# Attention and a mixture of experts on one core: maxima over two PSUM banks at a time, and small products in the exponentials' ring

## The chip, the core and the metric

The kernel runs on one core of a Trainium2 chip. Five instruction streams work side by side: TensorE (PE) multiplies matrices and writes to PSUM, VectorE (DVE) and ScalarE (ACT) read PSUM and compute elementwise or along a row, GpSimd (POOL) works on SBUF, and SyncE (SP) issues DMAs. Each stream runs in order and waits on semaphores. PSUM has eight banks, each of 128 partitions by 512 fp32 numbers. The metric is the time of one execution on the device in microseconds.

## The reference

Eight sequences of 512 tokens with 128 features go through one attention layer with 16 heads of size 8, a residual and a layer norm, then a mixture of 16 experts (top 8) with a shared expert, a residual and a layer norm. The change lies in attention alone:

```
result = embeddings @ w_qkv                       # (8, 512, 384)
q, k, v = ...                                     # (8, 16 heads, 512, 8) each
scores = einsum('bnqd,bnkd->bnqk', q, k) / sqrt(128)
probs = softmax(scores, axis=-1)
ctx = einsum('bnqk,bnkd->bnqd', probs, v)
x = layernorm(x + ctx)
x = layernorm(x + ffn(x))
```

## The kernel before

Attention runs batch by batch: a first batch, a loop over six, a last batch. A batch has four units of four heads, and a unit has 16 tiles (four heads by four tiles of 128 tokens), 64 in all. Each tile's scores are computed twice. Once as queries by keys ("query-side", line 1001, `score_q`): VectorE takes the maximum of every row out of PSUM (line 921, `take_maximum`), and nothing else is done with these scores. The maxima of a unit are turned by a small product (line 1045, `turn_maxima`), copied by ScalarE (`shift_raw`), split by POOL into a high and a low part, and sent by SP into two extra rows of the queries (`spread_shift`). The second time the scores are computed as keys by queries ("key-side", line 1008, `score_k`), with these rows among the inputs, so that the maximum is already subtracted; ScalarE exponentiates them (line 875) into `probs`. The query side runs two units ahead of the key side (`AHEAD`).

Each group of four exponentiated tiles is then weighted with the values (line 1021, `weigh_values`), four products of 32 columns that add into the bank `ps_sum`. I call this a weighted sum. Among the scores stand further products on TensorE: the projections of the next batch's queries and keys (two, line 1049), of its values (line 1057), the turning of two heads' summed contexts (line 340, `turn_context`, twice a batch) and the turned maxima (four). Each result is copied out of PSUM by ScalarE: `qk_raw`, `v_stage`, `context_raw`, `shift_raw`.

The order on TensorE is written out by hand: it issues query-side score i + 32 and key-side score i in turn, and tables of numbers say behind which score i the others stand. `WEIGH_AFTER` holds the 16 weighted sums, `QK_AFTER` and `V_AFTER` the projections, `CONTEXT_AFTER` and `MAX_AFTER` the others. In the loop the 21 long products (weighted sums, projections, context turns) come behind every third score.

PSUM's banks: `ps_k` has three for key-side scores, used in turn (`SCORE_SLOT`; a score waits until the exponential of the bank's last user is done). Four more (`ps_bank` and `ps_turned`) are shared in turn by query-side scores and all the small products (`bank_uses`, `wait_bank`). The eighth is `ps_sum`. In the last batch query-side scores end half-way, key-side scores from `TAIL` on use five banks, and two small products of which nothing is read (`keep_busy`) stand where the projections were.

After the last batch comes the feed-forward stage, with lines from 1170 on, which the change does not touch.

Of the kernel before, what the change touches and what calls it, by code (L numbers as in the profile page):

```python
# [28 lines left out]
P = 128  # L29
# [15 lines left out]
TURN = 56  # L45
SCORE_SLOT = [i % 3 if i < TURN else (TURN - i) % 3 for i in range(SCORES)]

BANKS = 4
# [4 lines left out]
LAST_SLOT = [SCORE_SLOT[i] if i < TAIL else (i - TAIL) % TAIL_SLOTS for i in range(SCORES)]  # L53

WINDOW = 3
# [12 lines left out]
def bank_uses():  # L71


    uses = []
    for i in range(SCORES):
        uses.append(("q", i))
# [4 lines left out]
        if i == X1_AFTER:  # L81
            uses.append(("x1", 0))
        if i in CONTEXT_AFTER:
            uses.append(("context", CONTEXT_AFTER.index(i)))
        if i == GATE_AFTER:
            uses.append(("gate", 0))
        if i == COMBINE_AFTER:
            uses.append(("combine", 0))
        if i in MAX_AFTER:
            uses.append(("max", MAX_AFTER.index(i)))  # L90
    assert len(uses) % BANKS == 0
# [3 lines left out]
USES = bank_uses()  # L95
BANK = {use: n % BANKS for n, use in enumerate(USES)}


def used_in(use, first, last, ahead=False):
    what, n = use  # L100
    if ahead:
        return what == "q" and n >= SCORES - UNIT * AHEAD
    if what in ("x1", "gate", "combine"):
        return last
    if what in ("qk", "v"):
        return not last
    if what == "q":
        return not last or n < UNIT * AHEAD
    if what == "max":
        return not last or n < GROUPS - 1  # L110
    return not (first and n == 0)


def bank_user_before(use, first, last, ahead=False):

    n = USES.index(use) - BANKS
    while n >= 0 and not used_in(USES[n], first, last, ahead):
        n -= BANKS
    if n >= 0:
        return USES[n], 0  # L120
    if ahead:
        return None
    n += len(USES)
    while not used_in(USES[n], False, False, first):
        n -= BANKS
    return USES[n], 1


# [15 lines left out]


def slot_user_before(i, last):

    slots = LAST_SLOT if last else SCORE_SLOT
    j = i - 1
    while (slots if j >= 0 else SCORE_SLOT)[j % SCORES] != slots[i]:  # L150
        j -= 1
    return j
# [136 lines left out]
class ContextState:  # L289


    def __init__(self, nc, ctx):
# [4 lines left out]
        self.ps_bank = [ctx.enter_context(nc.psum_tensor(f"ps_bank{i}", [P, SEQ], F32)) for i in range(BANKS - 1)]  # L297
        self.ps_k = [ctx.enter_context(nc.psum_tensor(f"ps_k{i}", [P, SEQ], F32)) for i in range(3)]
        self.ps_turned = ctx.enter_context(nc.psum_tensor("ps_turned", [P, SEQ], F32))
# [232 lines left out]
def attention(nc, whole, r, c, f, stream, nets_high, nets_low, nets_down, downs_high, downs_low, ident, x_tiles, xT,  # L532
              w_qkv, w_unit, w_nets, w_downs, gate_wT, expert_bias, q_rows, k_rows):
    with ExitStack() as ctx:
# [29 lines left out]
        ps_bank = c.ps_bank + [c.ps_turned]  # L564
# [3 lines left out]
        def bank(*use):  # L568
            return ps_bank[BANK[use]]
# [6 lines left out]
        def small_bank(last, *use):  # L576
            return ps_bank[LAST_BANK[use]] if last else bank(*use)
# [3 lines left out]
        def score_slot(i, last):  # L581
            return ps_tail[LAST_SLOT[i]] if last else ps_k[SCORE_SLOT[i]]
# [247 lines left out]
        def scalar(act):  # L830
# [35 lines left out]
            def body(b, first=False, last=False):  # L866
                for g in range(GROUPS):
                    u = GROUPS * b + g
                    for t in range(TILES):
                        for h in range(GROUP):  # L870
# [6 lines left out]
                            if i == 2 and not first:  # L877
                                copy_context(2 * b - 1, 1, False)
                            if i == 35:
                                copy_context(2 * b, 0, first)  # L880
                            if i == QK_AFTER[0] and not last:
                                stage_qk(b + 1, 0, bank("qk", 0))
                            if i == QK_AFTER[1] and not last:
                                stage_qk(b + 1, 1, bank("qk", 1))
                            if i == V_AFTER and not last:
                                stage_v(b + 1, bank("v", 0), False)
                            if i == max_after(g, last):
                                stage_shift(u + 1, small_bank(last and g == 2, "max", g))
                            if i == CONTEXT_AFTER[0] and not first:
# [645 lines left out]
```

## Time and profile before

| | |
|---|---|
| three runs, median (lowest to highest) | 691.33 us (689.03 to 692.84) |
| the profiled execution's span | 690.9 us |
| PE busy | 670.3 us, 97% |
| DVE busy | 577.2 us, 84% |
| ACT busy | 450.8 us, 65% |
| POOL busy | 359.9 us, 52% |

The span runs from the first to the last instruction of one profiled execution. The first 30 us load and project, attention then runs to about 371 us, and the feed-forward stage takes the rest. In the trace's timelines a row gives the start, the duration, the engine, the line and operation, the tile written and the tiles read, the number of instructions merged into the row, and in brackets the idle time before it and who ended it. Product records overlap: TensorE starts a product before the one before it has drained, so its cost is read from start to start.

### The profile page before, as it was taken

The numbers are of one execution on the slowest core, as the hardware profiler recorded it, in microseconds if no ns is written. First come the engines' busy times: TensorE is split into PE (matmuls) and PEld (weight loads), VectorE is DVE, ScalarE is ACT, GpSimd is POOL, SyncE is SP. The second block draws the span as 40 slices with busy tenths as digits, with TensorE's granted clock in tenths as the row PEclk, the third lists the DMA queues.
The fourth block names the chain that finished last, engine by engine and source line by source line (L and its number), as shares of the span: only waits on it lengthen the run. The fifth ranks groups of instructions, "written<-read, shape, count | busy, mean of one in ns | idle before, by whom it ended". The sixth has DMA issues, their size and how long they took to land.

```text
span 690.9 us, 13789 instructions
## 1 busy us (share of the span) xinstructions
PE 670.3 (97%) x3632; PEld 373.6 (54%) x3632; DVE 577.2 (84%) x1109; ACT 450.8 (65%) x860; POOL 359.9 (52%) x405
## 2 busy tenths in 40 slices
PE   7899999999999999999999999999999999999995
PEld 3333343443433443334335777777777777777773
DVE  7979999999999999999954777978788797978564
ACT  2277888888889898888897545445454545445431
POOL 3042533526335253344335867766766867766673
PEclk8579999999999999999999999999999999999998
DMA  5344242423324142251305041140606032150601
GB/s 166 105 155 139 93 157 67 142 69 102 114 84 133 61 137 79 84 161 32 113 3 225 21 197 50 56 205 0 260 0 259 1 144 116 37 222 0 261 0 31
DMA packets 33368, 73.98 MB, mean 107 GB/s; under 512 B 3616, under 2 KB 13088, under 8 KB 29120
## 3 DMA queue, kind: packets, MB, share of 16 engines
q1 hardware_dynamic: 32528, 71.46, 29.5%
q0 software_dynamic: 816, 2.23, 1.1%
q8 instruction: 11, 0.18, 0.1%
q14 instruction: 13, 0.11, 0.1%
HBM read 57.69 MB, written 15.47 MB: 106 GB/s over the span
## 4 chain that ended last, share of the span: by engine, by line
PE 84%; DVE 9%; issue 2%; POOL 2%; ACT 2%; DVEq 0%; POOLq 0%; ACTq 0%
PE ps_sum L1021 16%; PE ps_bank L1001 11%; PE ps_bank L1420 10%; PE ps_k L1454 9%; DVE maxima L921 8%; PE ps_k L1420 7%; PE ps_bank L1417 5%; PE ps_k L1008 5%; PE ps_k L1417 4%; PE ps_turned L1001 4%; PE ps_k L1450 2%; PE ps_k L1447 2%; PE ps_k L1448 2%; PE ps_turned L1049 1%; PE ps_bank L1049 1%
## 5 line engine op out<-in xcount | busy, mean ns | idle before, releaser
L875 ACT ACTIVATE probs<-ps_k 128x512 f32<-128x512 f32 x500 | 265.6, 604 | 46.1 <-PE ps_k L1008 43.3
L921 DVE TENSOR_REDUCE maxima<-ps_bank 128x1 f32<-128x512 f32 x384 | 245.5, 682 | 19.5 <-PE ps_bank L1001 13.1
L1262 POOL TENSOR_TENSOR hidden<-gated,weights 128x512 f32<-128x512 f32 x128 | 188.3, 1488 | 92.7 <-DVE gated L1371 82.3
L1008 PE MATMUL ps_k<-q_aug,k_aug 32*128 32x512 f32 x500 | 161.7, 491 | 0.6
L1001 PE MATMUL ps_bank<-k_aug,q_aug 32*128 32x512 f32 x384 | 138.2, 499 | 6.2 <-DVE maxima L921 4.7
L1021 PE MATMUL ps_sum<-probs,v_ones 128*32 128x512 f32 x1024 | 138.2, 612 | 0.3 <-ACT probs L875 0.3
L1001 PEld LDWEIGHTS ps_bank<-k_aug,q_aug 32*128 32x128 f32 x384 | 57.3, 191 | 108.9 <-DVE maxima L921 84.2
L732 POOL TENSOR_TENSOR shift<-shift_raw,ones 16x128 fp32r<-16x128 f32 x31 | 13.9, 447 | 186.4 <-ACT shift_raw L840 186.4
L1307 ACT ACTIVATE silu<-ps_k 128x512 f32<-128x512 f32 x64 | 38.3, 598 | 80.8 <-PE ps_k L1420 80.6
L921 DVE TENSOR_REDUCE maxima<-ps_turned 128x1 f32<-128x512 f32 x128 | 86.9, 679 | 2.2 <-PE ps_bank L1001 1.9
L1371 DVE TENSOR_TENSOR gated<-silu,ps_bank 128x512 f32<-128x512 f32 x80 | 53.6, 683 | 30.2 <-PE ps_bank L1420 16.5
L1307 ACT ACTIVATE silu<-ps_bank 128x512 f32<-128x512 f32 x72 | 43.2, 600 | 51.8 <-PE ps_bank L1420 51.6
L1008 PEld LDWEIGHTS ps_k<-q_aug,k_aug 32*128 32x128 f32 x500 | 68.8, 185 | 14.3 <-ACT probs L875 8.0
L1353 DVE TENSOR_TENSOR hidden_low<-hidden,hidden_high 128x512 fp32r<-128x512 f32 x64 | 72.0, 1125 | 4.8 <-ACT hidden_high L1292 4.0
L1454 PE MATMUL ps_k<-hidden,nets_down 128*128 128x512 f32 x144 | 73.5, 591 | 0.0
L1417 PE MATMUL ps_k<-x1T_high,nets_low 128*128 128x512 f32 x112 | 64.6, 577 | 0.5 <-issue 0.5
L1001 PE MATMUL ps_turned<-k_aug,q_aug 32*128 32x512 f32 x128 | 63.6, 497 | 1.5 <-DVE maxima L921 0.7
L1417 PE MATMUL ps_bank<-x1T_high,nets_low 128*128 128x512 f32 x158 | 62.8, 398 | 0.4 <-ACT silu L1307 0.4
L1420 PE MATMUL ps_bank<-x1T_high,nets_high 128*128 128x512 f32 x158 | 61.6, 390 | 0.0
L1420 PE MATMUL ps_bank<-x1T_low,nets_high 128*128 128x512 f32 x158 | 60.9, 393 | 0.0
L1292 ACT CAST hidden_high<-hidden 128x512 fp32r<-128x512 f32 x64 | 39.4, 615 | 9.7 <-POOL hidden L1262 8.9
L1420 PE MATMUL ps_k<-x1T_low,nets_high 128*128 128x512 f32 x112 | 44.1, 394 | 0.0
(150 smaller groups left out, 939.9 us busy)
## 6 DMA issues: line engine op xcount, KB each, us to landing
weights<-combine_rows SPq DMA_DIRECT2D x32, 1024.0 KB, 7.8
k_aug<-k_rows SPq DMA_DIRECT2D x31, 256.0 KB, 2.6
q_aug<-q_rows SPq DMA_DIRECT2D x31, 256.0 KB, 3.0
q_rows<-qk_high SPq DMA_DIRECT2D x16, 256.0 KB, 2.9
k_rows<-qk_high SPq DMA_DIRECT2D x16, 256.0 KB, 3.1
net_raw<-w_nets POOLq DMA_DIRECT2D x17, 128.0 KB, 2.4
xT_sb<-xT SPq DMA_DIRECT2D x8, 256.0 KB, 2.9
q_rows<-qk_low SPq DMA_DIRECT2D x8, 256.0 KB, 3.0
```

The lines of the kernel that those rows point to most:

```text
L875: act.activation(probs[:, t, h, :], score_slot(i, last)[:], ACT.Exp, scale=ATT_SCALE).then_inc(exp_done, 1)
L921: dve.tensor_reduce(maxima[:, parity, TILES * h + t:TILES * h + t + 1], bank("q", (i - UNIT * AHEAD) % SCORES)[:], AX_X, ALU.max).then_inc ...
L1001: return pe.matmul(bank("q", (i - UNIT * AHEAD) % SCORES)[:], q_aug[rows, g, t * P:(t + 1) * P], k_aug[rows, g, :], start=True, stop=True) ...
L1008: return pe.matmul(score_slot(i, last)[:], k_aug[rows, g, t * P:(t + 1) * P], q_aug[rows, g, :], start=True, stop=True).then_inc(scores_k, 1)
L1021: last = pe.matmul(ps_ctx[32 * h:32 * (h + 1), :], v_ones[:, g, t, h, :], probs[:, t, h, :], start=opens, stop=closes)
L1262: pool.tensor_tensor(hidden[:, s % RING, :], gated[:, s % UP_RING, :], r.weights[:, e, :], ALU.mult).then_inc(hidden_done, 1)
L1307: act.activation(silu[:, s % UP_RING, :], ps_gate[s % 2][:], ACT.Silu).then_inc(silu_done, 1)
L1353: dve.tensor_tensor(hidden_low[:, j % SPLIT_RING, :], hidden[:, n % RING, :], hidden_high[:, j % SPLIT_RING, :].bitcast(F32), ALU.subtract ...
L1371: dve.tensor_tensor(dst, silu[:, s % UP_RING, :], ps_up[s % UP_RING][:], ALU.mult).then_inc(gated_done, 1)
L1417: pe.matmul(dst[:], nets_low[:, s, j, :], r.x1T_high[:], start=True, stop=False)
L1420: return pe.matmul(dst[:], nets_high[:, s, j, :], x[:], start=False, stop=stop)
L1454: pe.matmul(ps_y[:], nets_down[:, n, :], hidden[:, n % RING, :], start=n == 0, stop=n == LAST).then_inc(down_done, 1)
```

## The change

Query-side scores go out in pairs (`score_q_pair`): two scores into the two neighbouring banks of a `ps_pair`, with one semaphore step behind both, ahead of the two key-side scores of the same two positions. There are two pairs (four banks). VectorE takes the maxima of both banks with one instruction whose result has two columns (`take_maxima`). All small products of attention now use the three banks of `ps_k` in turn with the key-side scores (`ring_uses`, `wait_ring`), 73 uses a batch. The tables are new: all products stand behind odd scores. In the last batch weighted sums and contexts have tables of their own, and the dummy products are gone. `ps_turned` becomes the name of the last bank of the pairs.

```diff
-TURN = 56
-SCORE_SLOT = [i % 3 if i < TURN else (TURN - i) % 3 for i in range(SCORES)]
-BANKS = 4
+PAIRS = SCORES // 2
+PAIR_BANKS = 2
+RING_BANKS = 3
+TURN = 65
...
-WEIGH_AFTER = [11, 14, 20, 23, 26, 29, 32, 35, 41, 44, 47, 50, 56, 59, 62, SCORES + 2]
-MAX_AFTER = [5, 20, 38, 53]
+QK_AFTER = [7, 13]
+V_AFTER = 25
+MAX_AFTER = [5, 21, 35, 53]
 LAST_MAX_AFTER = 32
-QK_AFTER = [5, 8]
-V_AFTER = 17
-CONTEXT_AFTER = [38, 53]
+CONTEXT_AFTER = [33, 55]
+LAST_CONTEXT_AFTER = [38, 53]
+WEIGH_AFTER = [9, 15, 19, 23, 29, 31, 37, 39, 43, 45, 49, 51, 57, 61, 63, SCORES + 3]
+LAST_WEIGH_AFTER = [9, 15, 19, 23, 27, 31, 32, 35, 41, 44, 47, 50, 56, 59, 62, SCORES + 3]
...
+def ring_uses():
     uses = []
     for i in range(SCORES):
-        uses.append(("q", i))
+        uses.append(("k", i))
         if i in QK_AFTER:
             uses.append(("qk", QK_AFTER.index(i)))
...
+USES = ring_uses()
+SLOT = {use: n % RING_BANKS if n < TURN else (TURN - n) % RING_BANKS for n, use in enumerate(USES)}
...
-            def take_maximum(u, b, i, parity, wait_turned):
+            def take_maxima(u, b, i, parity, wait_turned):
...
-                dve.wait_ge(scores_q, SCORES * b + i + 1)
+                dve.wait_ge(scores_q, PAIRS * b + i // 2 + 1)
                 h, t = q_head_tile(i)
-                dve.tensor_reduce(maxima[:, parity, TILES * h + t:TILES * h + t + 1],
-                                  bank("q", (i - UNIT * AHEAD) % SCORES)[:],
+                at = TILES * h + t
+                dve.tensor_reduce(maxima[:, parity, at:at + TILES + 1:TILES], c.ps_pair[i // 2 % PAIR_BANKS][:],
                                   AX_X, ALU.max).then_inc(scores_q_used, 1)
...
+            def score_q_pair(i):
                 g = i // UNIT
+                for j in range(2):
+                    h, t = q_head_tile(i + j)
+                    rows = slice(h * ROWS, (h + 1) * ROWS)
+                    last = pe.matmul(c.ps_pair[i // 2 % PAIR_BANKS][:, j, :], q_aug[rows, g, t * P:(t + 1) * P],
+                                     k_aug[rows, g, :], start=True, stop=True)
+                last.then_inc(scores_q, 1)
...
+            def wait_ring(use, slot, b, first, last):
+                user = ring_user_before(use, slot, first, last)
...
+                if what == "k":
+                    pe.wait_ge(exp_done, SCORES * b + n + 1)
...
-                        if maxima_of_next:
+                        if maxima_of_next and i % 2 == 0:
...
-                            wait_bank(("q", i), b, first, last)
-                            score_q((i + UNIT * AHEAD) % SCORES)
+                            pe.wait_ge(scores_q_used, PAIRS * b + (i + UNIT * AHEAD) // 2 - PAIR_BANKS + 1)
+                            score_q_pair((i + UNIT * AHEAD) % SCORES)
...
+                        wait_score_slot(i, b, first, last)
                         score_k(i, last)
-                        if i in QK_AFTER:
+                        if i in QK_AFTER and not last:
                             part = QK_AFTER.index(i)
-                            wait_bank(("qk", part), b, first, last)
-                            if last:
-                                keep_busy(bank("qk", part))
-                            else:
-                                pe.wait_ge(xT_loaded, DMA * (b + 2))
-                                project_qk(part, bank("qk", part)).then_inc(qk_projected, 1)
+                            wait_ring(("qk", part), SLOT["qk", part], b, first, last)
+                            pe.wait_ge(xT_loaded, DMA * (b + 2))
+                            project_qk(part, ring("qk", part)).then_inc(qk_projected, 1)
```

TensorE's stream in the loop, from one weighted sum (`ps_sum`) to the next, before (line 1001 is a query-side, 1008 a key-side score; REGISTER_ALU rows compute a semaphore's target):

```order
L1021 MATMUL ps_sum<-probs,v_ones 32x512 x4
L1033 REGISTER_ALU
L1001 MATMUL ps_bank1<-k_aug,q_aug 128x512
L1008 MATMUL ps_k2<-q_aug,k_aug 128x512
L1033 REGISTER_ALU
L1001 MATMUL ps_bank2<-k_aug,q_aug 128x512
L1008 MATMUL ps_k1<-q_aug,k_aug 128x512
L1033 REGISTER_ALU
L1001 MATMUL ps_turned<-k_aug,q_aug 128x512
L1008 MATMUL ps_k0<-q_aug,k_aug 128x512
L1013 REGISTER_ALU
L1021 MATMUL ps_sum<-probs,v_ones 32x512 x4
```

The same engine after the change, near the end of the loop's body, ahead of the weighted sum behind score 61 (line 985 is a pair of query-side scores, 993 a key-side score, 1006 a weighted sum):

```order
L985 MATMUL ps_pair1<-k_aug,q_aug 128x512 x2
L993 MATMUL ps_k1<-q_aug,k_aug 128x512
L1018 REGISTER_ALU
L993 MATMUL ps_k0<-q_aug,k_aug 128x512
L1065 REGISTER_ALU
L985 MATMUL ps_pair0<-k_aug,q_aug 128x512 x2
L1018 REGISTER_ALU
L993 MATMUL ps_k2<-q_aug,k_aug 128x512
L1018 REGISTER_ALU
L993 MATMUL ps_k1<-q_aug,k_aug 128x512
L998 REGISTER_ALU
L1006 MATMUL ps_sum<-probs,v_ones 32x512 x4
```

Where three scores of each kind stood between two weighted sums, four stand here, and the fourth goes to the bank of the first, `ps_k1`; in other places two stand.

Around a context turn, TensorE before (the turned context goes to `ps_turned`, the turned maxima to `ps_bank0`):

```order
L1001 MATMUL ps_bank1<-k_aug,q_aug 128x512
L1008 MATMUL ps_k1<-q_aug,k_aug 128x512
L1033 REGISTER_ALU
L1001 MATMUL ps_bank2<-k_aug,q_aug 128x512
L1008 MATMUL ps_k2<-q_aug,k_aug 128x512
L1033 REGISTER_ALU
L340 MATMUL ps_turned<-ident,context_T 128x128 x4
L1033 REGISTER_ALU
L1044 ISA
L1045 MATMUL ps_bank0<-ident,maxima 16x128
```

After, from score 53 to the context turn behind 55:

```order
L993 MATMUL ps_k0<-q_aug,k_aug 128x512
L1018 REGISTER_ALU
L1040 ISA
L1041 MATMUL ps_k1<-ident,maxima 16x128
L1065 REGISTER_ALU
L985 MATMUL ps_pair1<-k_aug,q_aug 128x512 x2
L1018 REGISTER_ALU
L993 MATMUL ps_k2<-q_aug,k_aug 128x512
L1018 REGISTER_ALU
L993 MATMUL ps_k0<-q_aug,k_aug 128x512
L323 MATMUL ps_k1<-ident,context_T 128x128 x4
```

The turned maxima and the turned context now both take `ps_k1`, a bank of the ring that the exponentials read, and stand two scores apart.

## Rows read from the trace of the kernel before

**Rows 1.** Busy time by stage: us; PE, PEld, DVE, ACT, POOL; granted clock, DMA, GB/s.

```profile
110.00:155.00 45.00, 44.54 (x312) 18.37 (x308) 42.48 (x71) 39.08 (x82) 17.63 (x29) 1.00 0.31 95
155.00:200.00 45.00, 44.60 (x310) 17.64 (x312) 42.12 (x71) 38.82 (x79) 19.72 (x34) 1.00 0.30 95
```

**Rows 2.** Timeline of VectorE: start, us, engine, line, operation, tiles, count, idle before.

```profile
136.80 0.68 DVE L921 TENSOR_REDUCE maxima<-ps_turned 128x1 f32<-128x512 f32 x1
137.42 1.89 DVE L921 TENSOR_REDUCE maxima<-ps_bank 128x1 f32<-128x512 f32 x3
139.22 0.68 DVE L921 TENSOR_REDUCE maxima<-ps_turned 128x1 f32<-128x512 f32 x1
...
157.38 1.29 DVE L921 TENSOR_REDUCE maxima<-ps_bank 128x1 f32<-128x512 f32 x2 [0.54 <-PE ps_bank L1001]
```

**Rows 3.** Timeline of TensorE: six scores of each kind and two weighted sums.

```profile
134.93 0.49 PE L1001 MATMUL ps_bank<-k_aug,q_aug 32*128 32x512 f32 x1
...
136.89 0.49 PE L1001 MATMUL ps_bank<-k_aug,q_aug 32*128 32x512 f32 x1
...
136.90 0.72 PE L1008 MATMUL ps_k<-q_aug,k_aug 32*128 32x512 f32 x2
137.23 0.39 PE L1001 MATMUL ps_bank<-k_aug,q_aug 32*128 32x512 f32 x1
137.55 1.06 PE L1021 MATMUL ps_sum<-probs,v_ones 128*32 128x512 f32 x8
138.55 0.49 PE L1001 MATMUL ps_turned<-k_aug,q_aug 32*128 32x512 f32 x1
```

**Rows 4.** Timeline of ScalarE: six exponentials, and those at one batch's end.

```profile
137.45 3.23 ACT L875 ACTIVATE probs<-ps_k 128x512 f32<-128x512 f32 x6 [0.39 <-PE ps_k L1008]
...
161.03 2.09 ACT L875 ACTIVATE probs<-ps_k 128x512 f32<-128x512 f32 x4 [0.39 <-PE ps_k L1008]
```

**Rows 5.** Chain of waits in order of time: first query-key projection of two batches.

```profile
121.72 1.05 PE ps_bank L1049 x2
...
163.84 1.06 PE ps_bank L1049 x2
```

**Rows 6.** Groups by line: the reduction over 64 elements; count, busy us, mean ns.

```profile
L494 DVE TENSOR_REDUCE total<-picked 128x4 f32<-128x64 f32 x8 | 1.8, 220 | 0.6
```

**Rows 7.** Timeline of TensorE: the four scores between two weighted sums.

```profile
160.47 0.50 PE L1008 MATMUL ps_k<-q_aug,k_aug 32*128 32x512 f32 x1
...
161.68 0.50 PE L1008 MATMUL ps_k<-q_aug,k_aug 32*128 32x512 f32 x1
162.11 1.06 PE L1021 MATMUL ps_sum<-probs,v_ones 128*32 128x512 f32 x8
163.11 0.50 PE L1001 MATMUL ps_turned<-k_aug,q_aug 32*128 32x512 f32 x1
```

**Rows 8.** Timeline of POOL and SP: splitting, writing and reloading rows.

```profile
171.45 1.27 POOL L745 TENSOR_TENSOR qk_low<-qk_raw,qk_high 128x512 fp32r<-128x512 f32 x1
...
172.75 0.52 SPq L640 DMA_DIRECT2D k_rows<-qk_low  x1
...
175.97 0.32 SPq L629 DMA_DIRECT2D k_aug<-k_rows  x1
```

**Rows 9.** DMA issues: count, KB of one, median us from issue to landing.

```profile
q_aug<-q_rows SPq DMA_DIRECT2D x31, 256.0 KB, 3.0
```

**Rows 10.** Timeline of TensorE: first scores of the last batch, maxima product behind 32.

```profile
328.86 0.50 PE L1001 MATMUL ps_turned<-k_aug,q_aug 32*128 32x512 f32 x1
...
350.47 0.28 PE L1045 MATMUL ps_bank<-ident,maxima 128*16 128x128 f32 x1
```

**Rows 11.** Busy time by stage: the stretch from 60 to 65 us.

```profile
60.00:65.00 5.00, 5.00 (x36) 1.40 (x36) 3.60 (x7) 3.08 (x7) 3.06 (x6) 0.66 0.40 117
```

**Rows 12.** Timeline of TensorE around 60 us.

```profile
59.06 0.50 PE L1001 MATMUL ps_bank<-k_aug,q_aug 32*128 32x512 f32 x1 [0.32 <-DVE maxima L921]
...
60.10 1.94 PE L1021 MATMUL ps_sum<-probs,v_ones 128*32 128x512 f32 x8
```

More of the change, by code:

```diff
@@ L80, in bank_uses, with used_in, ring_user_before, context_after @@
             uses.append(("v", 0))
-        if i == X1_AFTER:
-            uses.append(("x1", 0))
         if i in CONTEXT_AFTER:
             uses.append(("context", CONTEXT_AFTER.index(i)))
[L85 to L88, printed above, removed]
         if i in MAX_AFTER:
             uses.append(("max", MAX_AFTER.index(i)))
-    assert len(uses) % BANKS == 0
+    assert len(uses) % RING_BANKS == 1 and TURN % RING_BANKS == 2
     return uses
-USES = bank_uses()
-BANK = {use: n % BANKS for n, use in enumerate(USES)}
-def used_in(use, first, last, ahead=False):
+USES = ring_uses()
+SLOT = {use: n % RING_BANKS if n < TURN else (TURN - n) % RING_BANKS for n, use in enumerate(USES)}
+def used_in(use, first, last):
     what, n = use
[L101 to L118, printed above, removed]
+    if last and what in ("qk", "v"):
+        return False
+    return not (first and use == ("context", 0))
+def ring_user_before(use, slot, first, last):
+    n = USES.index(use) - 1
+    while n >= 0 and not (SLOT[USES[n]] == slot and used_in(USES[n], first, last)):
+        n -= 1
     if n >= 0:
         return USES[n], 0
-    if ahead:
+    if first:
         return None
     n += len(USES)
-    while not used_in(USES[n], False, False, first):
-        n -= BANKS
+    while SLOT[USES[n]] != slot:
+        n -= 1
     return USES[n], 1
+def context_after(last):
+    return LAST_CONTEXT_AFTER if last else CONTEXT_AFTER
+def weigh_after(last):
+    return LAST_WEIGH_AFTER if last else WEIGH_AFTER
 LAST_BANK = {("max", 2): 0, ("context", 0): 1, ("x1", 0): 0, ("gate", 0): 1, ("context", 1): 0, ("first gate", 0): 1,
@@ L561, in attention, with ring @@
         net_raw = sb("net_raw", [P, 2 * P])
-        ps_bank = c.ps_bank + [c.ps_turned]
+        ps_bank = c.ps_bank
         ps_k = c.ps_k
         ps_ctx = c.ps_sum
-        def bank(*use):
-            return ps_bank[BANK[use]]
+        def ring(*use):
+            return ps_k[SLOT[use]]
         def max_after(g, last):
@@ L576, in small_bank @@
         def small_bank(last, *use):
-            return ps_bank[LAST_BANK[use]] if last else bank(*use)
+            return ps_bank[LAST_BANK[use]] if last else ring(*use)
         ps_tail = ps_k + ps_bank[2:]
         def score_slot(i, last):
-            return ps_tail[LAST_SLOT[i]] if last else ps_k[SCORE_SLOT[i]]
+            return ps_tail[(i - TAIL) % TAIL_SLOTS] if last and i >= TAIL else ring("k", i)
         xT_loaded = sem("xT_loaded")
@@ L1023, in weigh_values @@
                 last.then_inc(context_step, 1)
-            def wait_bank(use, b, first=False, last=False, ahead=False):
-                user = bank_user_before(use, first, last, ahead)
+            def wait_ring(use, slot, b, first, last):
+                user = ring_user_before(use, slot, first, last)
                 if user is None:
@@ L1099, in body @@
+                        if i == V_AFTER and not last:
+                            wait_ring(("v", 0), SLOT["v", 0], b, first, last)
+                            project_v(ring("v", 0))
                         if i == X1_AFTER and last:
@@ L1108, in body @@
                             else:
[L1109 removed]
+                                wait_ring(("context", 1), SLOT["context", 1], b, first, last)
                             turn_context(pe, c, ident, 2 * b, 0, small_bank(last, "context", 1))
```

99 lines of the change are left out of this document (40 added, 59 removed).

## Prediction, made before the changed kernel ran

> **What bounds the kernel now.** I read the busy time by stage first, then each engine's timeline inside one batch, then the chain of waits for the period, and last the places where an engine idles. Between 110 and 200 us, two batches of attention, VectorE is busy 84.60 of 90 us, 94%, and ScalarE 77.90, 87% [rows 1]; TensorE shows 99%, but its records overlap, so its need has to be read from spacings. Back to back, three maxima starting at 137.42 hand over to the next at 139.22: 0.60 us each [rows 2]. TensorE, where nothing holds it, issues four score products at once, the next group 0.33 us later and the weighted sum 0.32 after that, which takes 1.00: three scores of each kind and a weighted sum cost 136.89 to 138.55, 1.66 us [rows 3]. Six scores with two weighted sums could so take 3.32; they take 134.93 to 138.55, 3.62, which is six maxima of 0.60. ScalarE runs six exponentials in 3.23, starts 0.53 apart [rows 4]. So VectorE ends last in the plain stretches: 64 × 0.60 = 38.4 us a batch of the 42.12 between one batch's first query-key projection and the next [rows 5]; most of the rest is VectorE waiting where a small product delays its scores, 0.54 at 157.38 [rows 2]. Note for what follows that the kernel places a long product (weighted sum, projection or context turn, about 1 us each) behind every third score, and that its exponentials' ring has three banks.
>
> **Part 1, half as many maxima, each over two banks.** A reduction of 64 elements takes 220 ns [rows 6], one of 512 takes 0.68 [rows 2]: 1.03 ns an element, so a pair costs 0.60 + 512 × 1.03 ns = 1.13 us and gives its banks back after 1.21. That saves 0.07 for each of 256 pairs, 17 us of VectorE's time, 2.1 a batch. Bounds: nothing saved is 1.20; two whole instructions without overlap are 1.36; the element cost alone is 1.06. Per batch VectorE then needs 32 × 1.13 plus two reciprocals (some 0.5), 36.7; even at 1.36 it is 44.0. The Trainium skill ("VectorE: DVE Perf Modes", the section on the TRN2 errata) gives an instruction that reads PSUM 120 cycles besides its elements, an estimate of 125 ns at 0.96 GHz, which would make 32 us of the 256 pairs. Rows 2 leave only 0.07 beside 512 elements; by neither does my sum change, since VectorE no longer ends last in it; by the page the first rival below would end 15 us lower.
>
> **Part 2, TensorE's issue.** Query-side scores now go out two at a time, ahead of two key-side scores. The four use different row groups, as the four that start at 136.89 do, so a pair of scores costs 0.33 [rows 3], and a pair with a long product behind it 1.33. The wait for VectorE is for a whole pair, two pairs back: issued at a group's start, a pair is ready about 0.6 later, as a score is for ScalarE [rows 4], and its banks are back some 1.8 after issue, while the pair after the next is issued 2.66 later or more (two groups of 1.33). In four-score groups the second pair may go out 0.3 late; the wait below hides that.
>
> **Part 3, where the long products stand, and the ring.** Every long product is now behind an odd score. Behind 3, 7, 9, 13, 15, 19, 23, 25, 29, 31, 33, 37, 39, 43, 45, 49, 51, 55, 57, 61 and 63 stand 21 of them: ten after two scores, eleven after four, and in four of these eleven the turned maxima take a ring bank too. The ring still has three banks, so the fourth score of a group waits until the first score of the same group has been exponentiated, and the long product is queued behind it on TensorE. The kernel before has one such group in each batch, around its end: the first score goes out at 160.47, the fourth at 161.68, the weighted sum at 162.11, the next group at 163.11: 2.64 us [rows 7]. The exponential between starts at 161.03, 0.56 after its score [rows 4], and its 0.60 ends just before 161.68. So far this happens once a batch; now eleven times. With the maxima in the group, the last score waits for the second exponential: 0.56 + 0.53 + 0.60 + 0.05 = 1.74, then 0.43 to the long product and 1.00 of it, 3.17. That the copies out of the ring also stand in ScalarE's line costs little: one ends before the 0.56 of the next score is over.
>
> Sum for a batch of the loop: 10 × 1.33 + 7 × 2.64 + 4 × 3.17 = 44.5; five products take 1.05 instead of 1.00 [rows 5], 0.25; together **44.8 against 42.1, 2.7 longer**, and six such batches 16.2. In this stretch TensorE and ScalarE hold each other up; VectorE has 8 us to spare, and its gain goes nowhere. If only the fourth score's wait were shorter by 0.15, eleven groups would give 1.7 back; that and as much to the other side are the bounds of this term (6 to 26).
>
> **Part 4, later projections.** The second query-key projection moves from behind score 8 to 13, and with it POOL's split, SP's writes of the rows and the reload of slot 0, which scores at 32 read, and the shift queued behind it on SP. The last split ends the wait for the last write; from that write's issue (172.75) to the reload's (175.97) go 3.2 us, and the reload of the query rows, 0.4 later, lands 3.0 after its issue [rows 8, 9]. By the groups above, 1.33 + 2.64 + 3.17 + 1.33 + 2.64 + 1.33, 12.4 us lie between that projection and score 32; copy (0.6), two splits of 1.27, a write's issue, write and reload make some 10.4. I cost it at nothing; the cover is about 2 us, and what is over that would be paid once a batch.
>
> **Part 5, the ends.** Before the first batch sixteen pairs save 16 × 0.07 = 1.1 us; the first batch itself loses as a loop batch does: +1.6, bounds -2 and +4, since part of it runs at the lower clock. In the last batch the dummy products are gone and no weighted sum stands between scores 3 and 9 or 9 and 15: a group of six scores costs three exponentials (0.53 each) more than one of four, 4.2, and 4.4 with the maxima's copy. The skipped value projection makes 24 to 27 like a group with maxima, 3.17. From score 63 to the end of the weighted sum behind 32 I get 2.64 + 4.4 + 4.2 + 2.64 + 3.17 + 3.17 + 2.64 + 1.4 = 24.2, against 328.86 to 350.47, 21.6 [rows 10]: +2.6. What follows is the same in both kernels, the whole feed-forward stage too.
>
> Total: 690.9 of the profiled execution + 16.2 + 1.6 + 2.6 = **711 us**. That execution is 0.4 below the median of the runs, which I leave aside.
>
> **Rivals.** One: VectorE's relief arrives. If nothing comes last in VectorE's place, a batch loses the 2.1 us that the pairs save, 40.0 instead of 42.1; seven batches and the 1.1 of the start make 16 us: **675**. ScalarE, 36.5 busy a batch by rows 1, would still fit. For it: VectorE is the bound of today's plain stretches. It decides when the eleven groups are each 0.25 us shorter than I say, 2.39 for four scores; against it, that group is in the trace, at 2.64, and its fourth score waits for an exponential. Between this and the forecast lies a wash, 688 to 699, if half the wait goes.
>
> Two: the stalls cost TensorE its clock. Before the scores at 59.06 TensorE had waited for maxima; the weighted sum at 60.10 then took 1.94, and the mean clock of 60 to 65 us is 0.66, which is a fall from 2.4 to 1.2 GHz for about 3 us [rows 11, 12]. One such fall in each batch costs about 2.5 us: **728**. For it: the new groups hold waits of 0.4 us and up to 2.2 us without a long product. Against it: the group at 160.47 has such a wait and the clock stays at 1.00 in its stretch [rows 1]. The Trainium skill ("TensorE: Matmul & The Clock Gate", the section on a second HAM failure mode) tells of a kernel that cycles through PSUM banks and whose short idle times between products made its clock swing; rows 12 agree that short waits can do it, rows 1 that they need not.
>
> That the change does not do what it says I rule out: the code issues one reduction where it issued two, and the listed order shows the scores in pairs.
>
> **How the numbers follow.** My forecast, 700 to 722, gets 0.65; the clock, 723 to 740, 0.14; the wash 0.11; the relief, 668 to 687, 0.10. From 696 to 727 leaves out the relief, a third of the wash and a third of the clock, under 2 in 10. A measurement of this kernel tells about 0.5% from no change, 3.5 us: faster than that 0.10 (the relief), within it 0.06 (the lower half of the wash), slower 0.84.
>
> **What would show it.** Right: a loop period near 44.8; VectorE busy about 82% of it; pairs about 1.13 apart where back to back; groups of four scores at 2.64 from one long product's end to the next, with the fourth score 0.05 behind the first's exponential. Wrong: a period under 42.1, or TensorE waiting for VectorE rather than for exponentials; reductions over 1.36; granted clock below 1.00 after 70 us; or TensorE waiting at score 32 for slot 0.

## The result, and the profile of the changed kernel

The changed kernel takes 731.9 us (median of five runs, 728.3 to 744.2) where the kernel before takes 691.8: a ratio of 1.059, 95% interval 1.053 to 1.065. The forecast was 711, with a range up to 727: the direction was right, the size was not. The profiled execution of the changed kernel spans 726.6 us, so 35.7 more than the 690.9 of before are to be found in the traces. The runs differ more than those of before, and the longer ones have the lower mean granted clock: 0.963 in the profiled one of 728.3, the shortest, 0.955 in the median one and 0.945 in one of 738.4.

First the page of the changed kernel: the granted clock in 40 slices, the chain by engine, and the reductions and exponentials with their busy time, mean ns and idle time.

```profile
PEclk8599999999999999999959999999999999999998
...
PE 84%; ACT 7%; DVE 3%; issue 2%; POOL 2%; ACTq 0%; POOLq 0%; DVEq 0%
...
L905 DVE TENSOR_REDUCE maxima<-ps_pair 128x2 f32<-128x1024 f32 x256 | 304.7, 1221 | 66.0 <-PE ps_pair L985 65.9
L858 ACT ACTIVATE probs<-ps_k 128x512 f32<-128x512 f32 x500 | 266.7, 602 | 70.0 <-PE ps_k L993 69.4
```

VectorE and ScalarE both wait for TensorE now, 66 and 70 us, and in the chain 7% are ScalarE's and 3% VectorE's. Then the busy time by stage, the stretches of [rows 1], and the same view where the granted clock, the third column from the end, falls (the columns are those of [rows 1]):

```profile
110.00:155.00 45.00, 43.45 (x287) 15.83 (x279) 37.49 (x34) 36.43 (x74) 16.56 (x27) 1.00 0.30 95
155.00:200.00 45.00, 43.11 (x282) 15.70 (x281) 37.70 (x34) 36.40 (x74) 16.67 (x27) 1.00 0.30 95
...
360.00:365.00 5.00, 4.71 (x23) 1.79 (x23) 3.73 (x4) 3.65 (x8) 3.30 (x6) 0.74 0.15 20
365.00:370.00 5.00, 4.65 (x20) 1.51 (x20) 2.83 (x3) 2.53 (x6) 0.00 (x0) 0.50 0.64 239
370.00:375.00 5.00, 5.00 (x18) 1.54 (x18) 3.26 (x4) 2.64 (x7) 0.36 (x1) 0.50 0.00 0
375.00:380.00 5.00, 4.65 (x21) 1.42 (x24) 2.70 (x3) 2.52 (x6) 1.94 (x4) 0.50 0.02 5
380.00:385.00 5.00, 4.65 (x25) 1.08 (x22) 2.71 (x4) 2.63 (x6) 0.00 (x0) 0.71 0.00 0
```

In the loop VectorE is busy 75.19 of 90 us, 84%, down from 94%: the pairs did shorten its work. The clock is 1.00 there. In the last batch it is 0.50 for some 20 us, which the kernel before does not show.

The timeline of TensorE gives the rest: first the first query-key projection of two batches, then a short group, a group of four scores, a short group and a group with maxima, and last the ends of the last batch.

```profile
129.80 1.12 PE L1045 MATMUL ps_k<-xT_sb,w_sb 128*128 128x512 f32 x2
...
202.87 0.50 PE L985 MATMUL ps_pair<-k_aug,q_aug 32*128 32x512 f32 x2
202.88 0.50 PE L993 MATMUL ps_k<-q_aug,k_aug 32*128 32x512 f32 x2
203.31 1.06 PE L1006 MATMUL ps_sum<-probs,v_ones 128*32 128x512 f32 x8
204.30 0.50 PE L985 MATMUL ps_pair<-k_aug,q_aug 32*128 32x512 f32 x2
204.31 0.50 PE L993 MATMUL ps_k<-q_aug,k_aug 32*128 32x512 f32 x2
204.69 0.50 PE L985 MATMUL ps_pair<-k_aug,q_aug 32*128 32x512 f32 x2
204.88 0.48 PE L993 MATMUL ps_k<-q_aug,k_aug 32*128 32x512 f32 x1
205.53 0.50 PE L993 MATMUL ps_k<-q_aug,k_aug 32*128 32x512 f32 x1 [0.16 <-ACT probs L858]
205.96 1.06 PE L1006 MATMUL ps_sum<-probs,v_ones 128*32 128x512 f32 x8
206.95 0.50 PE L985 MATMUL ps_pair<-k_aug,q_aug 32*128 32x512 f32 x2
...
208.38 0.50 PE L985 MATMUL ps_pair<-k_aug,q_aug 32*128 32x512 f32 x2
...
210.52 1.16 PE L323 MATMUL ps_k<-ident,context_T 128*128 128x128 f32 x8
211.60 0.50 PE L985 MATMUL ps_pair<-k_aug,q_aug 32*128 32x512 f32 x2
...
314.28 1.12 PE L1045 MATMUL ps_k<-xT_sb,w_sb 128*128 128x512 f32 x2
...
355.49 0.49 PE L985 MATMUL ps_pair<-k_aug,q_aug 32*128 32x512 f32 x2
...
386.14 0.28 PE L1041 MATMUL ps_pair<-ident,maxima 128*16 128x128 f32 x1
```

Between 129.80 and 314.28 lie four batches: 46.12 each, against 42.1. The group of four takes 204.30 to 206.95, 2.65, and its fourth score waits for an exponential, as [rows 7] showed it; the one with maxima 208.38 to 211.60, 3.22; the short groups 202.87 to 204.30 and 206.95 to 208.38, 1.43 each. Where the 35.7 us went: up to the first scores of the second batch 2.5 (78.77 against 76.26), the six batches of the loop 24.1 (355.49 − 78.77 = 276.7 against 328.86 − 76.26 = 252.6), from there to the maxima product behind score 32 of the last batch 9.0 (30.65 against the 21.61 of [rows 10]). Behind that nothing of note differs. The median run is another 3.6 longer than the profiled one; which of its stretches is longer no trace shows.

### The profile page after: what moved, and what is told of

Read it like the earlier page. It is cut to its first block, busy times and chain, and to the rows that moved or that the text cites. A ratio compares the mean times of both kernels' runs of the same rounds, so it can differ in the third digit from the quotient of the medians.

```text
span 726.6 us, 13316 instructions
## 1 busy us (share of the span) xinstructions
PE 691.1 (95%) x3626; PEld 369.3 (51%) x3626; DVE 566.9 (78%) x853; ACT 455.2 (63%) x860; POOL 360.5 (50%) x405
## 4 chain that ended last, share of the span: by engine, by line
PE 84%; ACT 7%; DVE 3%; issue 2%; POOL 2%; ACTq 0%; POOLq 0%; DVEq 0%
PE ps_sum L1006 17%; PE ps_k L993 10%; PE ps_pair L985 10%; PE ps_pair L1403 9%; PE ps_k L1437 8%; PE ps_k L1403 7%; ACT probs L858 6%; PE ps_pair L1400 5%; PE ps_k L1400 3%; PE ps_k L1045 2%; DVE maxima L905 2%; PE ps_k L1433 2%; PE ps_k L1430 2%; PE ps_k L323 2%; PE ps_k L1431 2%
## 5 line engine op out<-in xcount | busy, mean ns | idle before, releaser
L905 DVE TENSOR_REDUCE maxima<-ps_pair 128x2 f32<-128x1024 f32 x256 | 304.7, 1221 | 66.0 <-PE ps_pair L985 65.9
L985 PE MATMUL ps_pair<-k_aug,q_aug 32*128 32x512 f32 x512 | 129.5, 524 | 7.8 <-DVE maxima L905 7.0
L985 PEld LDWEIGHTS ps_pair<-k_aug,q_aug 32*128 32x128 f32 x512 | 49.9, 194 | 144.8 <-issue 69.6
L1354 DVE TENSOR_TENSOR gated<-silu,ps_pair 128x512 f32<-128x512 f32 x80 | 53.6, 684 | 30.4 <-PE ps_pair L1403 16.4
L1290 ACT ACTIVATE silu<-ps_pair 128x512 f32<-128x512 f32 x72 | 43.2, 600 | 51.8 <-PE ps_pair L1403 51.6
L1400 PE MATMUL ps_pair<-x1T_high,nets_low 128*128 128x512 f32 x158 | 62.9, 398 | 0.4 <-ACT silu L1290 0.4
L1403 PE MATMUL ps_pair<-x1T_high,nets_high 128*128 128x512 f32 x158 | 61.6, 390 | 0.0
L1403 PE MATMUL ps_pair<-x1T_low,nets_high 128*128 128x512 f32 x158 | 60.9, 393 | 0.0
L1403 PE MATMUL ps_k<-x1T_high,nets_high 128*128 128x512 f32 x112 | 44.0, 393 | 0.0
L1354 DVE TENSOR_TENSOR gated<-silu,ps_k 128x512 f32<-128x512 f32 x48 | 32.7, 682 | 12.2 <-POOL hidden L1245 4.2
```

The lines of the kernel that those rows point to most:

```text
L905: dve.tensor_reduce(maxima[:, parity, at:at + TILES + 1:TILES], c.ps_pair[i // 2 % PAIR_BANKS][:], AX_X, ALU.max).then_inc(scores_q_used, 1)
L985: last = pe.matmul(c.ps_pair[i // 2 % PAIR_BANKS][:, j, :], q_aug[rows, g, t * P:(t + 1) * P], k_aug[rows, g, :], start=True, stop=True)
L1290: act.activation(silu[:, s % UP_RING, :], ps_gate[s % 2][:], ACT.Silu).then_inc(silu_done, 1)
L1354: dve.tensor_tensor(dst, silu[:, s % UP_RING, :], ps_up[s % UP_RING][:], ALU.mult).then_inc(gated_done, 1)
L1400: pe.matmul(dst[:], nets_low[:, s, j, :], r.x1T_high[:], start=True, stop=False)
L1403: return pe.matmul(dst[:], nets_high[:, s, j, :], x[:], start=False, stop=stop)
```

## The experiments

In this table the period is the mean distance between the first query-key projections of successive batches in the loop; the times are medians, with 691.8 to 692.5 for the kernel before beside them. A dummy product is one of which nothing is read. The kernel before has three of them in its last batch, the third where the values' projection was; so have e3 and e8, while e5, e2, e6 and the changed kernel have none. It is therefore the period, and not the time, that compares the loops.

| kernel | long products | small products in | maxima | period | time |
|---|---|---|---|---|---|
| before | every third score | query banks | single | 42.10 | 691.8 |
| e3 | as changed | query banks | single | 44.81 | 712.7 |
| e5 | every third score | ring | single | 44.09 | 710.4 |
| e2 | every third score | ring | pairs | 44.42 | 710.8 |
| e8 | every third score | query banks | pairs | 43.89 | 707.5 |
| e6 | as changed | ring | single | 46.06 | 728.0 |
| changed | as changed | ring | pairs | 46.12 | 731.9 |

### Which part of the change costs the loop its time

My theory was that the spacing of the long products does it, and that pairs and the shared ring cost little; the rival was that pairs or ring do it. **e3** puts the new spacing alone into the kernel before (with the changed kernel's lists for the last batch too).

```diff
-WEIGH_AFTER = [11, 14, 20, 23, 26, 29, 32, 35, 41, 44, 47, 50, 56, 59, 62, SCORES + 2]
-MAX_AFTER = [5, 20, 38, 53]
-QK_AFTER = [5, 8]
-V_AFTER = 17
-CONTEXT_AFTER = [38, 53]
+WEIGH_AFTER = [9, 15, 19, 23, 29, 31, 37, 39, 43, 45, 49, 51, 57, 61, 63, SCORES + 3]
...
+MAX_AFTER = [5, 21, 35, 53]
+QK_AFTER = [7, 13]
+V_AFTER = 25
+CONTEXT_AFTER = [33, 55]
```

> The kernel before, with its one-bank maxima, its own banks for the small products and its dummy products, but with every long product, maxima product and context turn at the place where the changed kernel has it. Theory (the spacing does it alone): eleven groups of four scores and ten of two lengthen the period from 42.1 to 43.5 to 46 us, a little less than in the changed kernel since the small products take no bank of the ring; the time is 702 to 722. Rival (pairs or the shared ring do it): the period stays within 42 to 43 and the time within 1% of the kernel before.

TensorE's timeline of e3 shows the first projection of two batches:

```profile
182.00 1.12 PE L1059 MATMUL ps_bank<-xT_sb,w_sb 128*128 128x512 f32 x2
...
226.80 1.12 PE L1059 MATMUL ps_bank<-xT_sb,w_sb 128*128 128x512 f32 x2
```

The period is 44.81, 2.71 more than before, with the granted clock at 1.00 through the loop; the ratio is 1.029 (1.027 to 1.031). The spacing alone makes the kernel slower, without a pair or a shared bank. **e2** does the reverse: everything of the change but the spacing, the lines above in the other direction (and no list of its own for the last batch).

> The changed kernel with the pairs and the shared ring kept, but with every long product at the place where the kernel before has it, behind every third score. No dummy products in the last batch. Theory (the spacing of the long products sets the loop; pairs and shared ring cost little): the period falls from 46.1 to 39.5 to 42.5 us, as no group of four scores waits in a ring of three banks, and the time is 685 to 702. Rival (two banks given back at once, or the small products in the ring, make the loop long): the period stays at 45 to 46.5, and the time at 720 to 735.

Here the theory fell, and the rival's range missed too: the period came down to 44.42, between the 42.5 of the one and the 45 of the other, ratio 1.027 (1.024 to 1.030). So there is a second cause. TensorE's timeline of e2 shows a place, and the same place a batch later:

```profile
169.57 0.50 PE L993 MATMUL ps_k<-q_aug,k_aug 32*128 32x512 f32 x1
...
169.58 0.55 PE L993 MATMUL ps_k<-q_aug,k_aug 32*128 32x512 f32 x2
...
171.00 1.12 PE L1045 MATMUL ps_k<-xT_sb,w_sb 128*128 128x512 f32 x2 [0.70 <-ACT probs L858]
171.96 0.27 PE L1041 MATMUL ps_k<-ident,maxima 128*16 128x128 f32 x1
172.16 0.50 PE L985 MATMUL ps_pair<-k_aug,q_aug 32*128 32x512 f32 x2
...
215.43 1.12 PE L1045 MATMUL ps_k<-xT_sb,w_sb 128*128 128x512 f32 x2 [0.70 <-ACT probs L858]
```

Three scores fill the ring, and the projection behind them, which now needs a bank of it, waits 0.70 us for an exponential. A small product in the ring is a fourth score. **e5** and **e6** undo the pairs in e2 and in the changed kernel (the main lines of the edit).

```diff
-    dve.tensor_reduce(maxima[:, parity, at:at + TILES + 1:TILES], c.ps_pair[i // 2 % PAIR_BANKS][:],
+    dve.tensor_reduce(maxima[:, parity, at:at + 1], c.ps_bank[i % 4][:],
...
-    pe.wait_ge(scores_q_used, PAIRS * b + (i + UNIT * AHEAD) // 2 - PAIR_BANKS + 1)
-    score_q_pair((i + UNIT * AHEAD) % SCORES)
+    pe.wait_ge(scores_q_used, SCORES * b + i + UNIT * AHEAD - 4 + 1)
+    score_q((i + UNIT * AHEAD) % SCORES)
```

> The kernel of the run with every long product behind every third score, and in it the pairs undone as well: query scores go out one at a time, each maximum reads one bank and gives that bank back; the small products stay in the exponentials' ring. What is left of the change is the shared ring alone. Its period was 44.43 with pairs. Theory (the shared ring costs what that run lost against 42.11, since two projections, two turns of the context, the value projection and four turned maxima each take one of three banks until ScalarE has copied it): the period stays at 44.0 to 45.0, the time at 705 to 715. Rival (the pairs cost it, by giving two banks back at once): the period returns to 42.0 to 42.8, the time to 690 to 698.

> The changed kernel with the pairs alone undone: query scores one at a time, one-bank maxima; shared ring and long products as the change has them. Spacing alone gave a period of 44.81, the whole change 46.12. Theory (the 1.3 between them is the shared ring): the period is 45.7 to 46.5, the time 722 to 738. Rival (the pairs cost the 1.3): the period is 44.6 to 45.2, the time 712 to 722.

Both by the theory: 44.09 (ratio 1.027, 1.025 to 1.029) and 46.06 (1.055, 1.050 to 1.060). The shared ring costs 1.99 a batch at the old spacing (44.09 against 42.10) and 1.25 at the new (46.06 against 44.81); pairs on top of it 0.33 and 0.06. **e8** leaves the small products out of the ring and gives each a turn of the two pairs of query banks instead; the long products stand behind every third score, and the dummy products are back.

```diff
-    project_qk(part, ring("qk", part)).then_inc(qk_projected, 1)
+    wait_pair(("qk", part), b, first, last)
...
+    project_qk(part, small("qk", part)).then_inc(qk_projected, 1)
...
```

> Pairs of maxima, with long products at the places of the kernel before, and the small products out of the exponentials' ring: they take a turn of the two pairs of query banks, as in the kernel before they take a turn of its four single banks. Dummy products in the last batch as before. Theory (pairs cost nothing by themselves, and VectorE ended last in the plain stretches of the kernel before): the period is 40.0 to 42.1, the time 676 to 692. Rival (with one pair of banks given to a small product VectorE stands idle for a pair's whole turn): the period is 42.5 to 44.5, the time 694 to 708.

The rival: 43.89, ratio 1.022 (1.021 to 1.024). VectorE's timeline of e8 around the two projections, at 126.29 and 129.39, shows the price, with the idle time ahead of an instruction in brackets:

```profile
128.11 2.36 DVE L957 TENSOR_REDUCE maxima<-ps_pair 128x2 f32<-128x1024 f32 x2 [0.60 <-PE ps_pair L1038]
131.21 1.23 DVE L957 TENSOR_REDUCE maxima<-ps_pair 128x2 f32<-128x1024 f32 x1 [0.74 <-PE ps_pair L1038]
```

While a small product holds one of two pairs, VectorE has no second one to go on with. So pairs cost something by where they leave the small products. None of these arrangements comes near the kernel before.

### What the groups wait for

**e4** halves VectorE's work in the changed kernel, **e10** gives ring banks back earlier.

```diff
-    c.ps_pair[i // 2 % PAIR_BANKS][:],
+    c.ps_pair[i // 2 % PAIR_BANKS][:, :, 0:SEQ // 2],
```

```diff
-    act.activation(probs[:, t, h, :], score_slot(i, last)[:], ACT.Exp,
+    n = SEQ if first and g == 0 else SEQ // 2
+    act.activation(probs[:, t, h, 0:n], score_slot(i, last)[:, 0:n], ACT.Exp,
```

> The changed kernel with maxima over the first half of each score row alone, so that a pair takes VectorE about 0.6 us in place of 1.13 (the second half of the row is left out of the maximum). Theory (TensorE and ScalarE hold each other up, VectorE has time to spare): the loop's period stays within 45.6 to 46.2 us, the time within 1% of the changed kernel. Rival (a pair's longer hold on its two banks makes TensorE wait): the period falls by 1.5 us or more, the time by 10 us or more.

> The changed kernel with each exponential but those of the first unit over the first half of its scores (the second half of each row of weights is left out), so that ScalarE gives a ring bank back about 0.2 us earlier: 64 elements take 0.22, 512 take 0.60, so 256 some 0.39. Theory (a group of four scores waits in the ring for its first exponential): the groups of four fall from 2.65 to about 2.43, those with maxima from 3.2 to 2.75, the period from 46.12 to 42.3 to 43.5. Rival (TensorE's own products set the groups): the period stays at 45.5 to 46.2.

e4: period 46.13, the same to a hundredth, with reductions of 0.69 us in place of 1.22; 724.7 us, within 1% of the changed kernel. VectorE sets nothing in the changed loop. e10: period 42.88, and TensorE's timeline of it:

```profile
209.42 1.07 PE L1007 MATMUL ps_sum<-probs,v_ones 128*32 128x512 f32 x8
210.41 0.50 PE L986 MATMUL ps_pair<-k_aug,q_aug 32*128 32x512 f32 x2
...
212.84 0.50 PE L986 MATMUL ps_pair<-k_aug,q_aug 32*128 32x512 f32 x2
```

The group of four takes 210.41 to 212.84, 2.43, as worked out from the shorter exponential, those with maxima between 171.80 and 214.68 take 2.72 to 2.83, and the time is 695.7 us. The wait in the ring is shown as the cause of the long groups.

### What bounded the kernel before

The prediction said: VectorE ends last in its plain stretches. Then a faster VectorE should have helped there. **e9** takes half maxima in the kernel before, **e11** half exponentials, **e12** both (the same edits as in e4 and e10).

> The kernel before with each maximum over the first half of its score row alone (the second half is left out of the maximum), so that VectorE needs about 0.35 us for one in place of 0.60; nothing else. Prediction's reading (VectorE ends last in the plain stretches): six scores fall from 3.62 towards 3.3, the period from 42.11 to 39.5 to 41. Rival (the ring of three banks for the exponentials takes 3.6 for six scores as well, since the third score of every second group waits for the third exponential of the group before): the period stays at 41.6 to 42.2, and no faster VectorE could have shortened it.

> The kernel before with the same half exponentials (the second half of each row of weights is left out). Prediction's reading (VectorE alone ends last in the plain stretches, 0.60 for each score): the period stays at 41.6 to 42.2. Rival (the ring alone): it falls to 39 to 41. Were it to stay here and to stay under half maxima as well, both would hold at 3.6 for six scores, and each would have to be relieved to gain anything.

> The kernel before with half maxima and half exponentials together (the second half of each row is left out of both). Half maxima alone gave a period of 41.41, half exponentials alone 41.13, from 42.11. Theory (VectorE and the ring of three each hold at 3.6 for six scores, so one alone frees little): six scores come near the 3.32 that TensorE needs, and the period falls by more than the 0.70 and 0.98 together, to 37 to 40. Rival (TensorE's own products already end last at about 41): the period stays at 40.4 or above.

Periods: 41.41, 41.15 and 38.66, from 42.10. One alone frees 0.7 or 0.9, both together 3.4. The first two fall just outside the ranges written down for either reading, the third fits the theory. The times are 681.6, 685.4 and 660.1; 5.9 of the 10.6 us by which e9's profiled span is shorter are its earlier start, 73.64 against 79.56 at the first projection of the loop. In e12 the weighted sums stand as close as in [rows 3] where nothing held TensorE:

```profile
133.32 1.07 PE L1022 MATMUL ps_sum<-probs,v_ones 128*32 128x512 f32 x8
...
134.98 1.07 PE L1022 MATMUL ps_sum<-probs,v_ones 128*32 128x512 f32 x8
...
136.63 1.06 PE L1022 MATMUL ps_sum<-probs,v_ones 128*32 128x512 f32 x8
```

1.66 and 1.65 apart, the 3.32 for six scores that TensorE needs. In e9, where VectorE alone is relieved, six scores stay at 3.61 (128.94 to 132.55), and VectorE now waits for TensorE:

```profile
128.94 1.06 PE L1021 MATMUL ps_sum<-probs,v_ones 128*32 128x512 f32 x8
...
130.69 1.07 PE L1021 MATMUL ps_sum<-probs,v_ones 128*32 128x512 f32 x8
...
132.55 1.06 PE L1021 MATMUL ps_sum<-probs,v_ones 128*32 128x512 f32 x8
...
130.47 1.09 DVE L921 TENSOR_REDUCE maxima<-ps_bank 128x1 f32<-128x256 f32 x3 [0.78 <-PE ps_bank L1001]
```

In the kernel before two things hold six scores at 3.6: six maxima of 0.60, and a ring of three banks, whose third score in every second group waits for the third exponential of the group before. That wait stood in the trace of before already, in a row between the first two of [rows 3]:

```profile
135.27 0.38 PE L1001 MATMUL ps_turned<-k_aug,q_aug 32*128 32x512 f32 x1
135.47 0.50 PE L1008 MATMUL ps_k<-q_aug,k_aug 32*128 32x512 f32 x1
135.89 1.07 PE L1021 MATMUL ps_sum<-probs,v_ones 128*32 128x512 f32 x8
```

The third key-side score goes out 0.20 behind its query-side one, 0.06 after the exponential that held its bank has ended (134.81 and 0.60), and the weighted sum follows it by 0.42 instead of 0.32. These 0.30 are the whole distance from 3.32 to 3.62. VectorE's 94% was one of the two bounds; however fast VectorE became, the other stood.

### The clock in the last batch

**e1** puts the three dummy products back into the changed kernel's last batch, **e7** takes them out of the kernel before.

```diff
-    if i in QK_AFTER and not last:
+    if i in QK_AFTER:
         part = QK_AFTER.index(i)
...
+        if last:
+            project_qk(0, ring("qk", part))
...
```

```diff
-    if last:
-        keep_busy(bank("qk", part))
...
```

> The changed kernel, with the three dummy products put back into the last batch at the places where the other batches project the next batch's queries, keys and values (the kernel before has them there, the change drops them). Theory (the last batch lost the clock because a stretch of six scores had no long product between them): the granted clock of the last batch stays at 1.00, the stretch from the end of the loop to the maxima product of the last unit shortens from 30.6 us to 24 to 26, the loop's period stays at 46.1, and the time falls by 4 to 7 us, to 724 to 729. Rival (the clock fell for another reason, such as the added waits of the groups before): the clock falls all the same, and the three products cost 0 to 3 us more.

> The kernel before without the three dummy products in its last batch, nothing else. Theory (they keep the clock): after a stretch of six scores without a long product the granted clock falls to 0.5 for several us in the last batch, and the time is 3 to 8 us longer, 695 to 700; the loop's period stays 42.11. Rival (with one-bank maxima and its own spacing the kernel keeps its clock without them): the time is 0 to 2 us shorter.

e1: 721.9 us (721.5 to 722.5), less than the 724 to 729 expected, period 46.12. Its busy time by stage, in the last batch:

```profile
365.00:370.00 5.00, 4.62 (x35) 1.34 (x31) 4.16 (x4) 3.63 (x7) 0.00 (x0) 1.00 0.54 220
370.00:375.00 5.00, 4.86 (x30) 1.53 (x28) 3.89 (x4) 3.72 (x9) 2.32 (x4) 1.00 0.02 5
```

The clock stays at 1.00, and the stretch that took 30.65 takes 24.81 (354.59 to 379.40), although three products more stand in it. The profiled span falls by 6.7, the median run by 10.0, and the runs lie within about 1 us of each other, where those of the changed kernel differ by 10 and more. e7, busy time by stage again:

```profile
335.00:340.00 5.00, 4.63 (x28) 1.41 (x28) 3.95 (x8) 3.35 (x8) 2.86 (x5) 0.73 0.25 53
340.00:345.00 5.00, 4.26 (x28) 1.01 (x20) 4.51 (x8) 4.05 (x8) 0.00 (x0) 0.84 0.53 205
345.00:350.00 5.00, 5.00 (x35) 1.37 (x29) 3.31 (x6) 2.84 (x7) 2.32 (x4) 0.75 0.02 5
```

The clock falls here too, though for less time, and the kernel takes 694.6, ratio 1.0036 (1.0016 to 1.0056): 2.8 us, a little under what I expected. The dummy products hold the clock in both kernels.

How much their absence costs is not the same everywhere. In e4 and e6, which have no dummy products either, the clock falls at the same place, but comes back sooner. Of e4, busy time by stage:

```profile
360.00:365.00 5.00, 4.71 (x20) 1.45 (x16) 1.99 (x3) 3.17 (x6) 0.68 (x2) 0.50 0.65 194
365.00:370.00 5.00, 4.50 (x28) 1.49 (x24) 2.49 (x4) 3.17 (x7) 0.00 (x0) 0.86 0.14 59
```

By the clocks of such stretches I estimate some 7 us at the lower clock in e4 and in e6, and some 20 in the profiled run of the changed kernel. In e10, without dummy products and with its exponentials halved, the clock does not fall at all in the last batch: it is 1.00 from 60 to 400 us, and the stretch that ends at 361.57 in the changed kernel takes 2.75 up to its weighted sum (341.55 to 344.30) in place of 3.37. So the missing products alone need not bring the clock down: with shorter waits in the ring it held, in the one trace there is.

## Why the prediction was right in direction and wrong in size

- **Part 1, the pairs: held.** Two pairs in a row take VectorE 2.36 and one 1.23, so they are 1.13 apart, as worked out from [rows 2, 6]. The Trainium skill ("VectorE: DVE Perf Modes", the section on the TRN2 errata) adds 120 cycles to an instruction that reads PSUM; the trace shows 2 × 0.60 − 1.13 = 0.07 us saved for an instruction less, not the 0.125 estimated from that. (256 times 0.07 is 18 us, where I wrote 17.) Neither changes the sum, as e4 shows.
- **Part 2, the short group: failed in size.** I took 0.33 from a group's first score to the long product, from [rows 3]. There the weighted sum follows a second round of scores, 0.32 after it. In a short group the only four scores stand right behind a long product, and the next one starts 0.43 later (202.87, 203.31). The same 0.43 stood in [rows 7], 161.68 to 162.11, and I had used it in part 3. From the starts of the 21 long products between 175.90 and 222.03: ten short groups 14.53 us, seven of four 18.85, four with maxima 12.75; I had 13.3, 18.5 and 12.7 and 0.25 for longer products, 44.8 in all. The batch is 1.3 longer than that, 7.9 us in six. Ten short groups at 1.43 in place of 1.33 make 1.0 of it, 6 us in six; most of the rest lies in the groups of four.
- **Part 3, the ring: held.** 2.65 to 2.84 where I had 2.64, and 3.13 to 3.26 where I had 3.17; e10 shows the mechanism. What I put into one term, though, are two causes that e3 and e5 part: the spacing 2.7 by itself, the small products in the ring 2.0 by themselves, 4.0 together.
- **Part 4: held.** The 21 groups hold no wait for a reload: in the six loop batches TensorE's idle time ahead of scores is ended by exponentials alone. So the later projections cost nothing.
- **Part 5, the ends: failed in the last batch.** The stretch of [rows 10] was to take 24.2; it takes 30.65. With the clock held, in e1, it takes 24.81 with the dummy products in it. I noted that they were gone, and priced only the waits of six scores that their absence leaves, not the clock; that term stood at nothing. The 6.4 is partly luck of the execution, since the clock stays down for 20 us in one and some 7 in others. One term of the 24.2 is also too large by my own working: in a group of six scores without maxima the last waits for the third exponential, two more than in a group of four, which makes 3.7 and not 4.2. The first batch cost 2.5 in place of 1.6; e1, the same up to there, reaches its first projection of the loop 0.9 earlier (82.76 against 83.69), so this much lies between two executions.
- **The bound of the kernel before: half the truth.** "VectorE ends last" was read from 0.60 × 6 = 3.6. That the ring gives the same 3.6, by a row at 135.47 that I had in front of me, I did not see; with it the first rival, relief, would have had no chance to speak of: even half maxima free only 0.7 a batch (e9).
- **The second rival: right in kind, wrong in place.** The clock does fall, but not once a batch: it stays at 1.00 through the loop, with waits of 0.16 to 0.31 in six or seven of the eleven groups of a batch, and falls once, behind a stretch of six scores without a long product (358.20 to 361.57). There it costs 5.8 (30.65 against the 24.81 of e1), not 2.5. My sign for this, clock below 1.00 after 70 us, came true.

The sum: 7.9 us of the loop, 6.4 of the last batch and 0.9 of the first lie between 711 and the 726.6 that was profiled. That the loop's size of 44.8 came near 46.12 is not luck: its mechanism is the one that e3, e5 and e10 show.

## What to carry to other kernels

An engine that is busy 94% need not be the only bound: before costing its relief, work out the same stretch for the next resource (here when the bank that a score needs comes back: the wait for its exponential, those in front of it, and its own), since two that give the same number must both be relieved. A product that moves into a ring counts there like any other user; price it as a wait. A product of which nothing is read may be there to hold the clock: when an edit drops one, price the stretch that is left at the lower clock as well.

## What the runs showed of the hardware that I had not expected

- A long product starts 0.43 us behind four scores that run at once right after another long product (202.87, 203.31), also 0.43 behind a single score that had waited for its bank (205.53, 205.96), and 0.32 behind the second round in [rows 3]. No run here isolates why.
- The clock fell behind the stretch from 358.20 to 361.57, in which TensorE had scores and one product of maxima to do, with waits between, and then stayed at 0.50 of full speed (1.2 in place of 2.4 GHz) for some 20 us, in which the same groups with their waits went on: a weighted sum at 366.38 takes 1.94 there. Waits of 0.16 to 0.31 in six or seven groups of every loop batch did not bring it down. The Trainium skill ("TensorE: Matmul & The Clock Gate", the section on a second HAM failure mode) describes a kernel whose short idle times between groups of products made the clock swing; the last batch shows one fall and one rise, the loop none.
- One VectorE reduction over 256, 512 and 1024 elements of PSUM takes 0.42, 0.68 and 1.22 us (e9, the kernel before, the changed kernel): about 1.04 ns an element.
